# Row sums of four multiplied units by VectorE adds instead of ones-matmuls

**Profiler page.** One profiled execution on the slowest core, in us unless ns is written; L12 is line 12 of the kernel. 1 busy time (PEld: TensorE's weight loads), 2 busy tenths in 40 slices (PEclk: granted clock), 3 DMA queues, 4 the chain that ended last, 5 costly groups with the idle time before them and its releaser, 6 DMA issues.

```text
span 1168.0 us, 12067 instructions
## 1 busy us (share of the span) xinstructions
PE 1060.4 (91%) x4608; PEld 840.4 (72%) x4608; DVE 835.8 (72%) x816; ACT 685.1 (59%) x799; POOL 62.7 (5%) x28
## 2 busy tenths in 40 slices
PE   3097989898999899899999999999999999999996
PEld 1085878677788677667676778877788878887885
DVE  5587767479775787754567877867846774478996
ACT  2645764584443666643737676756745673377773
POOL 0101101100110100100100100101000100001000
PEclk9597989899999999899999999999999999999999
DMA  9979778676545586664455889987957995588984
GB/s 387 421 297 368 271 307 316 257 282 253 216 171 190 216 339 255 239 246 145 153 207 208 296 318 341 343 295 254 339 209 276 330 350 209 192 300 319 369 308 180
DMA packets 44984, 320.40 MB, mean 274 GB/s; under 512 B 5120, under 2 KB 5376, under 8 KB 6528
## 3 DMA queue, kind: packets, MB, share of 16 engines
q1 hardware_dynamic: 44928, 319.64, 73.4%
HBM read 317.53 MB, written 2.10 MB: 274 GB/s over the span
## 4 chain that ended last, share of the span: by engine, by line
issue 75%; PE 14%; DMA 4%; DVE 3%; ACT 2%; POOL 1%; SPq 0%; POOLq 0%; ACTq 0%; DVEq 0%
PE acc L1058 7%; DMA raw<-a_cols 4%; PE acc L1083 4%; DVE a_low L921 1%; ACT a_high L656 1%; PE E L1069 1%; ACT raw L641 1%; PE E L1075 1%; POOL rstd L518 1%; DMA raw<-a_rows 1%; PE E L987 1%; DVE ybuf L929 1%; PE E L949 1%; PE E L973 0%; DVE stats L673 0%
## 5 line engine op out<-in xcount | busy, mean ns | idle before, releaser
L921 DVE TENSOR_TENSOR a_low<-raw,a_high 128x2048 fp32r<-128x2048 f32 x260 | 591.6, 2289 | 234.5 <-ACT a_high L656 145.6
L656 ACT CAST a_high<-raw 128x2048 fp32r<-128x2048 f32 x196 | 373.1, 1914 | 193.5 <-PE acc L1083 136.2
L1058 PE MATMUL acc<-a_high,h_high 128*128 128x512 f32 x1280 | 411.1, 403 | 59.1 <-ACT a_high L656 39.6
L1058 PE MATMUL acc<-a_high,h_low 128*128 128x512 f32 x1280 | 401.3, 395 | 0.0
L1083 PE MATMUL acc<-a_low,h_high 128*128 128x512 f32 x1280 | 340.8, 395 | 15.7 <-DVE a_low L921 15.6
L1058 PEld LDWEIGHTS acc<-a_high,h_high 128*128 128x128 f32 x1280 | 239.8, 191 | 119.6 <-ACT a_high L656 43.3
L1083 PEld LDWEIGHTS acc<-a_low,h_high 128*128 128x128 f32 x1280 | 239.7, 189 | 78.4 <-DVE a_low L921 28.6
L1058 PEld LDWEIGHTS acc<-a_high,h_low 128*128 128x128 f32 x1280 | 244.4, 191 | 52.9
L651 ACT ACTIVATE a_high<-raw 128x1024 fp32r<-128x1024 f32 x128 | 134.2, 1052 | 64.4 <-PE acc L1083 60.5
L518 POOL TENSOR_TENSOR rstd<-veps,mhalf 128x8 f32<-128x8 f32 x16 | 51.2, 3201 | 898.0 <-DVE veps L682 898.0
L641 ACT ACTIVATE raw<-raw 128x1024 f32<-128x1024 f32 x38 | 39.9, 1051 | 40.6 <-DMA raw<-a_cols 40.6
(11 more groups left out here) (93 smaller groups left out, 476.6 us busy)
## 6 DMA issues: line engine op xcount, KB each, us to landing
raw<-a_rows SPq DMA_DIRECT2D x196, 1024.0 KB, 5.8
raw<-a_cols SPq DMA_DIRECT2D x96, 1024.0 KB, 5.6
held<-a_rows SPq DMA_DIRECT2D x8, 1024.0 KB, 6.9
x<-x_in SPq DMA_DIRECT2D x4, 512.0 KB, 8.6
out<-x SPq DMA_DIRECT2D x4, 512.0 KB, 7.8
par<-params SPq DMA_DIRECT2D x1, 707.5 KB, 8.9
brow<-rows SPq DMA_DIRECT2D x2, 64.0 KB, 8.4
alpha_col<-alpha SPq DMA_DIRECT2D x1, 0.5 KB, 9.4
```

Of the source, the lines that this page charges most:

```text
L656: nc.scalar.copy(a_high[:, s % SPLIT, :], landed_in(unit)).then_inc(act_unit, 1)
L921: nc.vector.tensor_tensor(a_low[:, s % SPLIT, :], new, a_high[:, s % SPLIT, :].bitcast(F32), ALU.subtract).then_inc(dve_unit, 1)
L1058: nc.tensor.matmul(acc[:, r.bank, bass.ts(c, BANK)], part[:, b, :], a_high[:, slot, column(jb, c)], start=unit == r.first and jb == 0 and ...
```

**Starting point.**

| | before |
|---|---|
| median of 3 runs | 1171.27 us (1170.55 to 1174.96) |
| profiled execution: time, span | 1169.78 us, 1168.0 us |
| TensorE busy | 1060.4 us (91%) |
| VectorE busy | 835.8 us (72%) |
| ScalarE busy | 685.1 us (59%) |
| row-sum matmuls of the sweep, L1069 and L1075 | 96 and 96 |

**Reference program.**

```python
def _L0_gnn_ref(X, A, W, b):
    A_hat = A + jnp.eye(n, dtype=A.dtype)
    d_inv_sqrt = A_hat.sum(axis=1) ** (-0.5)
    A_norm = d_inv_sqrt[:, None] * A_hat * d_inv_sqrt[None, :]
    H = A_norm @ X
    return H @ W.T + b
...
h = jnp.maximum(_layernorm(x, axis=-1), 0.0)
x = x + _L0_gnn_ref(h, adj, L0_gnn_W, L0_gnn_b)
```

**Patch.** The four units (3, 0, k) are multiplied as before. Their row sums are no longer made by ones-matmuls: VectorE copies the first unit into ybuf and adds the other three to it, each right after the unit's subtraction, and TensorE sums ybuf with ones once, ahead of the fifth unit of the row. The buffer of a raw unit is freed for the next load after the add too. The other edits keep the old F units (without products) apart from the new ones.

```diff
@@ -34,6 +34,7 @@
 
 SUMS_ON = {"S": "rows by act", "V": "rows by dve", "F": "rows by fold"}
 HELD = VU
+FOLDED = {(3, 0)}
 
 
 def sweep():
@@ -52,7 +53,8 @@
         elif what in SUMS_ON:
             out.append((i, *rest[i].pop(0), [], SUMS_ON[what]))
         else:
-            out.append((i, int(what), shared[i, int(what)].pop(0), [L0], "rows"))
+            j = int(what)
+            out.append((i, j, shared[i, j].pop(0), [L0], SUMS_ON["F"] if (i, j) in FOLDED else "rows"))
     return out
 
 
@@ -106,7 +108,7 @@
 
     out, turn = [], 0
     for unit, (g, j, k, products, sums) in enumerate(LOADS):
-        if sums == SUMS_ON["F"]:
+        if sums == SUMS_ON["F"] and not products:
             out.append(RAW + k)
         elif unit < SWEEP and products and not sums:
             out.append(out[LOADS.index((g, j, k, [], SUMS_ON["F"]))])
@@ -482,6 +484,8 @@
                 if old is not None:
                     if LOADS[old][3]:
                         sp.wait_ge(dve_unit, SPLIT_NO[old] + 1)
+                        if LOADS[old][4] == SUMS_ON["F"]:
+                            sp.wait_ge(dve_folds, same_kind_before(old) + 1)
                     elif LOADS[old][4] == SUMS_ON["S"]:
                         sp.wait_ge(act_summed, same_kind_before(old) + 1)
                     else:
@@ -630,9 +634,11 @@
                     if unit == ROW_END[g] + ROW_HIGH_AT[g]:
                         weight(g)
                         high_part(g, 0, g)
-                if unit >= UNITS or LOADS[unit][4] in (SUMS_ON["V"], SUMS_ON["F"]):
+                if unit >= UNITS:
                     continue
                 g, j, k, products, sums = LOADS[unit]
+                if not products and sums != SUMS_ON["S"]:
+                    continue
                 if not products:
                     act.wait_ge(landed[SLOT[unit]], 16 * landings(unit))
                     for jb in range(JB):
@@ -795,7 +801,7 @@
                     mine = slice(g * GB, (g + 1) * GB)
                     dve.wait_ge(act_summed, SUMS_ENDED[g][SUMS_ON["S"]])
                     dve.wait_ge(dve_summed, SUMS_ENDED[g][SUMS_ON["V"]])
-                    nc.vector.tensor_reduce(rsum[:, mine], rpart[:, mine, g + (len(FOLDS[g]) > 0):NG], AX.X, ALU.add)\
+                    nc.vector.tensor_reduce(rsum[:, mine], rpart[:, mine, g + (not LOADS[FOLDS[g][0]][3] if FOLDS[g] else 0):NG], AX.X, ALU.add)\
                         .then_inc(rows_added, 1)
                     dve.wait_ge(rows_added, 2 * g + 1)
                     dve.wait_ge(row_spread, g + 1)
@@ -920,14 +926,14 @@
                     wait(dve, pe_unit, s - SPLIT + 1)
                     nc.vector.tensor_tensor(a_low[:, s % SPLIT, :], new, a_high[:, s % SPLIT, :].bitcast(F32),
                                             ALU.subtract).then_inc(dve_unit, 1)
-                elif sums == SUMS_ON["F"]:
+                if sums == SUMS_ON["F"]:
                     if k == 0:
                         wait(dve, row_done, g)
                         nc.vector.tensor_copy(ybuf[:, :], new).then_inc(dve_folds, 1)
                     else:
                         dve.wait_ge(dve_folds, same_kind_before(unit))
                         nc.vector.tensor_tensor(ybuf[:, :], ybuf[:, :], new, ALU.add).then_inc(dve_folds, 1)
-                else:
+                elif not products:
                     b = g * GB + k * JB
                     nc.vector.tensor_reduce(rpart[:, b:b + JB, j], new.rearrange("p (b i) -> p b i", b=JB),
                                             AX.X, ALU.add).then_inc(dve_summed, 1)
```

**Predicted.** VectorE, not TensorE, was taken to pace the four units; the fourth cast's delay outweighs TensorE's 3.5 us saving, and about 4 us carried to the end give 1175 us, no change within 0.5%, range 1169 to 1181 us.

**Outcome.** Run time went up by 0.71%.

| | before | after |
|---|---|---|
| median (9 runs each) | 1170.11 us (1167.73 to 1174.96) | 1178.66 us (1175.73 to 1181.25) |
| ratio, 95% interval | | 1.0071 [1.0052, 1.0090] |
| profiled execution: time, span | 1169.78 us, 1168.0 us | 1178.46 us, 1176.7 us |
| TensorE busy | 1060.4 us | 1061.7 us |
| VectorE busy | 835.8 us | 843.6 us |

The kernel became slower by 0.7%, 8.5 us by the medians. Its profiled execution is 8.7 us longer, and 5.2 us of that are there when the sweep ends: the last low matmuls of the row group (L1083 before, L1089 after) begin at 216.43 us before and at 221.67 us after.

A forecast was written before the change was run, and what follows sets the result against it.

The forecast's parts named there:

- TensorE's gain of some 3.5 us by work alone: Row's first four units: ones-matmuls removed, some 7.8 us, against one added fp32 fold; TensorE's work alone would gain about 3.5 us.
- The fold: TensorE's added fp32 sum of ybuf ahead of the fifth unit: about 4 us at full clock, 6 us at mean clock 0.71.
- The delay of the weighting: VectorE's 3.5 us ahead of group 2's saving moves ScalarE's weighting from 166.64 to near 170.3 us, fourth cast 170.1 to 174.
- The slower end: TensorE's idle time drops the granted clock, the fold and fifth unit run near half speed: about 1179 us; no separate chance.
- the dry spell: TensorE, with spare units ahead, runs out of work for about 4 us, waiting for the fourth unit's late cast.
- About 4 us are carried to the end: Fifth unit ends near 189.2 instead of 185.1 us; later visits wait for ScalarE's copy of the last sum, so about 4 us persist.

**Why the prediction was right in its path and short in its size.**

The prediction gave 1175 us with a range of 1169 to 1181 us, and took "no change within 0.5%" for the likeliest outcome. The time was 1178.66 us against 1170.11 us: inside the range, but 0.7% slower, an outcome that it gave a chance of 0.28. It had named an end near 1179 us, by a fall of the clock, as the strongest way to be slower; the time came out there, but not by that way.

**The main cause.** The loss comes from a late cast, not from the work that was moved. VectorE's copy and add of the first two units, 3.5 us, stand ahead of the saving of the previous row group's sums. On that saving hang GpSimd's power and ScalarE's weighting, and in ScalarE's order the fourth unit's cast stands behind the weighting. TensorE, now through with three units by about 171.8 us, went dry for 5.70 us (from about 171.8 to 177.53 us). With only the weighting put behind that cast, one number in the schedule, and the same adds, fold and later release of the raw buffers, the kernel took 1170.61 us, a ratio of 1.0011 [0.9995, 1.0027] to the kernel before, where the change as made has 1.0071 [1.0052, 1.0090].

**TensorE's gain of some 3.5 us by work alone: right, and used up by VectorE.** With the weighting put behind the cast, the fourth unit started 4.3 us earlier than before the change, counted from the first; two waits for VectorE (1.35 and 1.00 us) and the fold (3.1 us) then brought the sixth to within 0.2 us of its old place. Without these two waits and one of 0.96 us ahead of them the gain would be some 3.2 us, by an estimate (the three waits less the 0.15 us by which the sixth unit was late). The fold was predicted at 4 us and took 3.0 us, and the fifth unit behind it took 5.0 instead of 4.6 us.

**The delay of the weighting: right in kind, mis-sized.** The prediction said that it would begin near 170.3 us instead of 166.64, the cast near 174 instead of 170.1, and that TensorE would be dry for about 4 us. It began at 172.15 us and the cast at 175.59 us, and TensorE was dry for 5.70 us. Of the missing 1.9 us of the weighting nearly all are GpSimd's: its power had taken 1.64 us as it began in a gap of VectorE, and the prediction gave no more time to it. In the changed kernel VectorE goes on without a gap, and the power took 3.65 us: the subtraction beside it ended near 170.6 us, the power near 172.1 us. With VectorE made to wait for it, it took 1.64 us again and the cast came 2.0 us earlier. The Trainium skill, SBUF — State Buffer, section "SBUF: two separate sides", says that a VectorE operation with two inputs in SBUF and a GpSimd operation that reads SBUF take turns on one pair of ports, each for its whole length. The trace agrees as to GpSimd's turn, as the power ended 1.5 us behind the subtraction; it does not show VectorE held for the length of the power, as the add that began at 170.48 us took its usual 2.29 us. The shorter fold hid a part of the delay that the prediction lacked: at the sixth unit the changed kernel was 5.1 us late, counted from the first, where about 4 us were predicted.

**The slower end: its number came, its way did not.** The prediction's way to 1179 us was that the dry spell lowers the clock, and that the fold and the fifth unit then run near half speed. The clock fell: after the stretch from 170 to 175 us, in which TensorE was busy 1.21 us, it was 0.50 (1.2 of 2.4 GHz) from 175 to 180 us. But of the row's work behind the dry spell only the fourth unit ran at it; from 182 us on it was 1.00 again. The fold and the fifth unit took 3.0 and 5.0 us, no longer than the 3.1 and 5.0 us with the sums saved one unit earlier, where the clock stayed at 1.00 over 170 to 185 us. The fourth unit lost next to nothing by it, as the fold had to wait for VectorE's last add: that add ended 4.53 us after the unit's start, and the fold began at 4.73 us, where these are 4.52 and 4.58 us with the sums saved earlier. So the lower clock explains some 0.2 us of the delay in the sweep, and that the time came out near 1179 us is luck.

**"About 4 us are carried to the end": the delay carried, its size did not hold.** At the sweep's end the delay is 5.2 us, and all of that goes on, as ScalarE's copy of the last sum waits for TensorE there (it began at 217.55 us before and at 222.79 us after). By the end of the profiled executions it is 8.7 us. Of the further 3.5 us, 1.6 us arise at one place: after a wait of TensorE of 2.3 us for VectorE, the step from a unit's low matmuls to those of the next was 6.3 us (286.37 to 292.70 us) instead of 4.7 us (281.06 to 285.74 us), and the mean granted clock from 260 to 310 us is 0.97 against 1.00. Another 0.9 us arise near 630 us, where a power of GpSimd took 3.65 us beside a subtraction, and 1.64 us before the change, when it began 0.22 us ahead of that subtraction. Both steps stand in the profiled executions of all five other kernels too, also in that with the weighting moved, whose median is close to that of the kernel before. So nothing ties them to the late cast, and why the clock fell at that place in these six and not before is not settled. The prediction had no term for them. How a shift in the sweep shows in the whole time stays open within some 3 us: with the weighting moved the sixth unit came 4.9 us earlier than in the changed kernel and the median is about 8 us lower; with VectorE held until the power had ended it came 1.9 us earlier and the median is only 0.9 us lower.

**What to carry to other kernels.**

Before work is moved to an engine that has spare time, list what stands behind it in that engine's order: here 3.5 us of VectorE work delayed a few sub-microsecond steps, and through two other engines the operand of the busy one. Work taken from the bounding engine is a gain only if its operands can come earlier as well; otherwise it turns into idle time, and the engine's clock may fall with it. The remedy is to look at the order of the small steps: moving one of them by a unit gave back nearly the whole loss (1170.61 instead of 1178.66 us), though no gain over the kernel before, as TensorE then waited for VectorE's adds.

**What the runs showed of the hardware.**

- A power of 128 x 8 elements on GpSimd took 1.64 us where VectorE was still as it began, and 3.65 us where a 2.29 us subtraction had begun 0.13 us before it; holding VectorE back turned 3.65 into 1.64 us in the same place. In the kernel before such a power took 2.55 us where a copy of 1.23 us had begun 0.17 us before it: in both cases that is the rest of VectorE's operation and 1.49 us more. Where an addition with one operand in PSUM, the memory that TensorE writes (1.22 us), had begun 0.17 us before it, it took 1.64 us. A subtraction that began 0.22 us behind a power of 1.64 us took its usual 2.29 us.
- With VectorE held for the power, TensorE's waits of 2.01 and 1.42 us, with a little work between them, were followed by a granted clock of 0.53 from 175 to 180 us, as the single wait of 5.70 us of the changed kernel was by 0.50; with the sums saved earlier, where the waits were 0.25, 1.32, 0.27 and 1.00 us, it stayed at 1.00. One wait of 2.36 us, near 281 us in the kernel before, left the clock at 1.00 up to 292 us; in the six other kernels the wait of the same unit, 2.32 to 2.38 us, stands in a stretch from 280 to 292 us with a mean clock of 0.86.
- An fp32 fold of four matmuls shows as eight matmul records, 3.0 us from the first to the next unit, where four of the rounded matmuls with ones take 0.94 us from start to start. The first two rounded matmuls behind it took 0.86 us to the next, instead of 0.46 us.
